# Implied waits left out, mask rows as two row tiles, the quantised norm on VectorE, weights prepared in pieces, and a new order

**Trace summary.** How to read it: one execution, slowest core, us unless ns; L and a number is a source line. 1 busy time by engine, 2 the same in 40 slices (tenths; PEclk the granted TensorE clock), 3 DMA queues, 4 the chain that set the end, 5 groups by cost and what they waited for, 6 DMA issues and landing times. The chain is left out here.

```text
span 1400.9 us, 41209 instructions
## 1 busy us (share of the span) xinstructions
PE 1213.6 (87%) x12884; PEld 877.0 (63%) x12884; DVE 1075.5 (77%) x3314; ACT 1054.6 (75%) x3778; POOL 763.0 (54%) x532
## 2 busy tenths in 40 slices
PE   1688989999899999989998999989899999989876
PEld 1566666666666666666666666666666666666642
DVE  4458778878878887887788788878878887888862
ACT  1458877887887788788778878877887887788752
POOL 1455565565556556555655665565566556556620
PEclk9879999999999999999999999999999999999986
DMA  2000000000000000000000000000000000000000
GB/s 79 8 13 9 17 11 14 15 15 7 15 15 11 11 15 15 7 15 15 13 9 15 15 7 15 15 13 9 15 15 8 15 15 15 7 15 11 10 3 6
DMA packets 42417, 19.51 MB, mean 14 GB/s; under 512 B 6853, under 2 KB 41991, under 8 KB 42378
## 3 DMA queue, kind: packets, MB, share of 16 engines
q1 hardware_dynamic: 40938, 18.20, 4.6%
q10 hardware_dynamic: 1440, 0.83, 0.2%
HBM read 14.82 MB, written 4.19 MB: 14 GB/s over the span
## 5 line engine op out<-in xcount | busy, mean ns | idle before, releaser
L358 POOL TENSOR_TENSOR z_P<-b_O,b_cf 128x2560 f32<-128x2560 f32 x64 | 290.8, 4543 | 5.3 <-POOL b_cf L346 0.4
L339 POOL TENSOR_TENSOR b_VP<-b_wv,b_GX 128x2560 f32<-128x2560 f32 x64 | 286.7, 4479 | 5.0
L324 POOL TENSOR_TENSOR a_xb<-xin,a_bv 128x128 f32<-128x128 f32 x64 | 29.1, 455 | 428.4 <-DVE x L946 428.4
L499 ACT ACTIVATE c_E<-bank,c_max 128x64 f32<-128x64 f32 x1024 | 234.0, 425 | 1.3 <-DVE c_max L978 1.3
L606 PE MATMUL bank<-W1K,d_XP 128*128 128x512 f32 x384 | 189.0, 630 | 0.0
L381 ACT ACTIVATE b_O<-bank 128x260 f32<-128x260 f32 x128 | 42.6, 384 | 127.6 <-PE bank L606 127.6
L480 ACT ACTIVATE b_E<-bank,b_max 128x64 f32<-128x64 f32 x512 | 117.1, 423 | 7.3 <-DVE b_max L973 7.3
L606 PEld LDWEIGHTS bank<-W1K,d_XP 128*128 128x128 f32 x384 | 70.0, 196 | 79.7 <-issue 79.7
L954 DVE TENSOR_TENSOR b_cmp<-bank,b_GX 128x64 f32<-128x64 f32 (+3 forms) x256 | 56.0, 223 | 58.9 <-ACT b_GX L381 58.8
L986 DVE TENSOR_TENSOR z<-z_P 128x1280 f32<-128x1280 f32 x64 | 98.2, 1535 | 0.0
L317 POOL TENSOR_TENSOR ln_r<-ln_v,halfneg 128x3 f32<-128x3 f32 x68 | 58.7, 863 | 62.1 <-DVE ln_v L925 54.9
(11 more groups left out here) (178 smaller groups left out, 3475.6 us busy)
## 6 DMA issues: line engine op xcount, KB each, us to landing
cin<-ctx_dram SPq DMA_DIRECT2D x128, 64.0 KB, 1.9
xin<-x_dram SPq DMA_DIRECT2D x64, 64.0 KB, 1.8
out_dram<-y SPq DMA_DIRECT2D x64, 64.0 KB, 1.6
mrow<-mask_dram SPq DMA_DIRECT2D x64, 0.1 KB
w1raw<-w_dram SPq DMA_DIRECT2D x1, 256.0 KB
m_wk<-m_wk_dram ACTq DMA_DIRECT2D x1, 256.0 KB, 3.8
w2raw<-w_dram SPq DMA_DIRECT2D x1, 256.0 KB
m_wq<-m_wq_dram ACTq DMA_DIRECT2D x1, 256.0 KB, 5.4
```

Of the source, the lines that this page charges most:

```text
L339: sig(nc.gpsimd.tensor_tensor(b_VP[:, :, :, :], g, v, ALU.mult), "b_VP")
L358: sig(nc.gpsimd.tensor_tensor(z_P[:, :, :, :], a, c, ALU.mult), "z_ZP")
L499: last = nc.scalar.activation(c_E[:, h, g % J4, g // J4, :], bk[:, g * SEQ:(g + 1) * SEQ], ACT.Exp, bias=c_max[:, h, g:g + 1])
```

**Timings so far.**

| | before |
|---|---|
| median of 3 runs | 1399.74 us (1398.57 to 1402.97) |
| profiled execution | 1403.01 us, span 1400.9 us |
| PE busy | 1213.6 us (87%), 12884 matmuls |
| DVE busy | 1075.5 us (77%) |
| ACT busy | 1054.6 us (75%) |
| POOL busy | 763.0 us (54%) |

**Computes.**

```python
def act_quant(x):
    scale = 127.0 / jnp.clip(jnp.max(jnp.abs(x), axis=-1, keepdims=True), 1e-05)
    return jnp.clip(jnp.round(x * scale), -128, 127) / scale

x = x + _L0_xattn_ref(_layernorm(x), ctx_1024, ctx_1024, ...)           # a_*
x = x + _L0_ffn_ref(_layernorm(x), ...)                                  # b_*, z_*
    # wv = topk_mask(x@Ws, 2) * sigmoid(x@Ws); v = sum_e wv[h,e] * (x@Wv[e]); softmax(q k^T / 8) v
    # out = sum_e topk_mask(x@Wd, 2)[h,e] * attn[h] @ Wo[e]
x = x + _L1_xattn_ref(_layernorm(x), ctx_1024, ctx_1024, mask, ...)      # c_*
    # scores = where(mask, q k^T / sqrt(8), -1e8), 16 heads of 8
x = x + _L1_ffn_ref(_layernorm(x), w1, conv_w, conv_b, w2)               # d_*
    # h = silu(conv1d(bit_linear(x, w1))); bit_linear(h, w2); both inputs through act_quant
```

**Patch.** Waits that another wait of the same part already implies are left out. The mask is loaded into 33 partitions, so that the two mask matmuls use rows 0 and 32. The norm of the d block, its scaling, and the small products b_wv and b_cf move to VectorE; the sigmoid's copy goes. Weights come by four semaphores, and the preparation is spread over parts of the lists. The lists are in a new order, with most lags one higher. The diff, cut:

```diff
-            def b_sigmoid(t, i):        # ScalarE: b_sg = b_th + 1
...
-            def norm(s, tiles, o, done_, free):   # ScalarE: d_xn = x3 * rstd + nmr
...
-            def d_scale(t, i):          # ScalarE
-                need(act, "d_sc", t + 1)
-                need(act, "d_GTs", t)
-                sig(nc.scalar.activation(d0[:, P:2 * P], d_xn[:, :], ACT.Identity, bias=posround[:, :],
-                                         scale=d_s[:, 3:4]), "d_q2")
...
+            def d_norm(t, i):           # VectorE
+                need(dve, "x3_rstd", t + 1)
+                need(dve, "d_GTs", t)
+                b = stat["x3"][i]
+                sig(v.tensor_scalar(d0[:, P:2 * P], x3[i][:, :], b[:, 6:7], b[:, 9:10], ALU.subtract, ALU.mult), "d_xn")
+
+            def d_scale(t, i):          # VectorE
+                need(dve, "d_sc", t + 1)
+                sig(v.tensor_scalar(d0[:, P:2 * P], d0[:, P:2 * P], d_s[:, 3:4], ROUND, ALU.mult, ALU.add), "d_q2")
...
-                masked = c_ng[:, :].rearrange("p (b k) -> p b k", b=2).unsqueeze(2).broadcast_to([1, 2, J4, SEQ])
-                for bk in (c0, c1):
-                    mm(bk[:, :].rearrange("p (b j k) -> p b j k", b=2, j=J4), onesb[0:1, :], masked, True, False)
+                for q, bk in ((0, c0), (32, c1)):
+                    masked = c_ng[q:q + 1, :].rearrange("p (b k) -> p b k", b=2).unsqueeze(2)
+                    mm(bk[:, :].rearrange("p (b j k) -> p b j k", b=2, j=J4), onesb[q:q + 1, :],
+                       masked.broadcast_to([1, 2, J4, SEQ]), True, False)
...
             run(pool, [
-                (3, b_vgates), (3, b_vprod), (1, a_bias), (5, c_bias_add), (2, ln_pow), (3, b_coef), (3, z_prod),
-                (5, rstd_x3)], {2: late})
+                (-1, first), (5, rstd_x3), (4, c_bias_add), (2, b_vprod), (0, a_bias), (1, ln_pow), (1, late),
+                (2, z_prod)])
...
             run(act, [
-                (5, d_scale), (2, b_ks), (1, a_exp), (5, d_xt), (4, c_exps0), (2, b_exp), (4, c_exps1), (2, b_pt),
-                (1, a_pt), (4, c_pt0), (3, z_t), (3, c_masks), (4, c_pt1), (5, d_tanh), (2, b_os), (4, c_ot),
-                (0, a_xt), (1, b_norm), (-1, a_norm), (3, c_norm), (1, b_xt), (3, c_xt), (0, a_qkvs), (1, b_gxs),
-                (3, c_qs), (5, d_gt), (1, b_tanh), (3, c_vs), (1, b_qs), (1, b_sigmoid), (4, d_norm)])
+                (2, b_qs), (2, b_ks), (0, a_norm), (5, d_xt), (4, c_exps0), (2, b_exp), (4, c_exps1), (2, b_pt),
+                (1, a_pt), (4, c_pt0), (3, z_t), (4, c_pt1), (5, d_tanh), (2, b_os), (4, c_ot), (0, a_xt),
+                (1, b_norm), (3, c_norm), (1, b_xt), (0, a_qkvs), (3, c_xt), (1, b_gxs), (5, d_gt), (1, b_tanh),
+                (3, c_masks), (3, c_qs), (3, c_vs), (0, a_exp)])
...
             run(pe, [
-                (3, c_turnp0), (1, b_turnp), (2, z_turn), (0, a_mix), (3, c_turnp1), (2, z_down), (3, c_values),
-                (1, b_values), (3, c_turno), (-1, a_turn), (3, c_down), (0, b_turn), (-1, a_proj), (2, c_turn),
-                (0, b_gatevals), (2, c_proj), (-1, a_scores), (4, d_turng), (0, b_queries), (0, b_keys),
-                (4, d_down), (2, c_scores), (3, d_turn), (0, b_scores), (-1, a_turnp), (3, d_hidden)], {-1: late_sums, 0: late_taps, 1: late_rest, 2: late_end})
+                (4, c_turnp0), (3, z_turn), (4, late_end), (4, c_turnp1), (1, a_mix), (3, z_down), (3, late_rest),
+                (4, c_values), (2, b_values), (4, c_turno), (0, a_turn), (0, first), (2, late_taps), (4, c_down),
+                (1, b_turn), (0, a_proj), (3, c_turn), (1, b_gatevals), (5, d_turng), (0, a_scores),
+                (0, late_sums), (3, c_proj), (1, b_queries), (1, b_keys), (3, c_scores), (4, d_turn), (5, d_down),
+                (1, b_scores), (0, a_turnp), (4, d_hidden), (1, b_turnp)])
...
             run(dve, [
-                (2, b_maxes), (-1, bn_x), (3, z_sum), (2, b_vsum), (3, z_end), (1, a_end), (3, bn_x2), (1, bn_x1),
-                (4, c_recips), (-1, aggr_x), (3, aggr_x2), (1, aggr_x1), (4, c_normalise), (1, ln_vareps),
-                (5, d_silu), (2, b_recips), (1, ln_negmean), (5, d_gabsmax), (4, c_end), (4, bn_x3), (5, d_grsc),
-                (4, aggr_x3), (4, vareps_x3), (5, d_grcp), (5, d_gcoef), (5, d_gscale), (1, b_compare),
-                (3, c_spread), (1, b_ranks), (4, nmr_x3), (1, b_masks), (4, d_absmax), (4, d_rsc), (4, d_rcp),
-                (0, a_max), (5, d_end), (4, d_unscale), (3, c_max0), (3, c_max1), (0, a_recip)], {-1: late_sums, 0: late_quant, 1: late_copies, 2: late_rest})
+                (2, b_maxes), (4, c_max1), (3, z_sum), (2, b_vsum), (3, z_end), (-1, bn_x), (1, a_end), (3, bn_x2),
+                (4, c_recips), (1, bn_x1), (3, aggr_x2), (-1, aggr_x), (1, aggr_x1), (4, c_normalise),
+                (1, ln_vareps), (5, d_silu), (2, b_recips), (1, ln_negmean), (2, b_coef), (3, late_rest),
+                (0, late_sums), (5, d_gabsmax), (-1, first), (5, d_grsc), (4, c_end), (4, bn_x3), (5, d_grcp),
+                (5, d_gscale), (4, aggr_x3), (1, late_taps), (2, late_copies), (4, vareps_x3), (1, b_compare),
+                (0, a_max), (0, late_scales), (1, b_ranks), (3, c_spread), (1, b_masks), (4, d_norm),
+                (1, b_vgates), (4, d_absmax), (4, d_rsc), (4, d_rcp), (4, d_scale), (4, d_unscale), (3, c_max0),
+                (0, a_recip), (5, d_gcoef), (5, d_end)])
```

More of the change, by code:

```diff
@@ L27 @@
 R1, J4 = 4, H1 // 4
+MR = 32 + 1
 VW = HD + 1
@@ L44 @@
 LOOP_FROM, LOOP_TO = (LAG_MAX + 3) // 2 * 2, (TILES + LAG_MIN) // 2 * 2
-SETUP_FIRST = 4
-SETUP_SUMS, SETUP_BIAS = SETUP_FIRST + 4, SETUP_FIRST + 13
+SETUP_LN, SETUP_FIRST, SETUP_SUMS = 1, 4, 8
+SETUP_BIAS = SETUP_SUMS + 1
 SETUP_Q = SETUP_BIAS + 8
-SETUP_V = SETUP_Q + TAPS * HC + TAPS + 2
+SETUP_V = SETUP_Q + TAPS * HC + 5 + TAPS + 2
 LN = (("x", 2), ("x1", 0), ("x2", -2))
@@ L110, in moe_transformer @@
         convb = sb("convb", [3, HID])
-        cb_hi, cb_mid, cb_lo = (sb(n, [3, HID], BF16) for n in ("cb_hi", "cb_mid", "cb_lo"))
-        cb_r1, cb_r2, cb_s1, cb_s2 = (sb(n, [3, HID]) for n in ("cb_r1", "cb_r2", "cb_s1", "cb_s2"))
+        cb_h, cb_h2 = sb("cb_h", [3, HID], BF16), sb("cb_h2", [3, HID], BF16)
+        cb_nr, cb_low = sb("cb_nr", [3, HID]), sb("cb_low", [3, 1])
         CB = sb("CB", [3, HID], BF16)
@@ L118, in moe_transformer @@
         cin1 = [sb(f"cin1_{i}", [P, D]) for i in range(2)]
-        mrow = [sb(f"mrow{i}", [1, TOK], U8) for i in range(2)]
+        mrow = [sb(f"mrow{i}", [MR, TOK], U8) for i in range(2)]
         x1 = [sb(f"x1_{i}", [P, D]) for i in range(2)]
@@ L138, in moe_transformer @@
         b_K = sb("b_K", [P, J0, TOK])
-        b_th, b_sg, b_wv = (sb(n, [P, NG]) for n in ("b_th", "b_sg", "b_wv"))
+        b_th, b_wv = (sb(n, [P, NG]) for n in ("b_th", "b_wv"))
         b_cmp = sb("b_cmp", [P, 2 * H0, E, E - 1])
@@ L216, in step, with once, run @@
                     part(t, (par + lag) % 2)
-        def run(eng, program, after={}):
+        def once(t):
+            return not isinstance(t, int) or t > 0
+        def run(eng, program):
             assert all(LAG_MIN <= lag <= LAG_MAX for lag, _ in program)
@@ L229, in run @@
                 step(program, n, n % 2)
+        a_weights = [
+            (a_wq[:, :], w["a_wqT"]), (a_wk[:, :], w["a_wkT"]), (a_wv[:, :], w["a_wvT"]),
+            (a_bq[:, :], w["a_bq"]), (a_bk[:, :], w["a_bk"]),
+            (a_bv[:, :], w["a_bv"].broadcast_to([P, P]))]
         first_weights = [
@@ L235, in moe_transformer @@
             (c_bq[:, :], w["c_bq"])]
[L236 to L239, removed]
+        b_weights = [
             (m_wg[:, 0:NG], w["m_ws"]), (m_wg[:, NG:2 * NG], w["m_wd"]),
@@ L257, in _, with first, late @@
         def _(sp):
-            for dst, src in first_weights:
-                sp.dma_start(dst, src).then_inc(w_first, 16)
-            def late():
+            def first(t, i):
+                if once(t):
+                    return
+                for dst, src in first_weights:
+                    sp.dma_start(dst, src).then_inc(w_first, 16)
+                for dst, src in b_weights:
+                    sp.dma_start(dst, src).then_inc(w_b, 16)
+            def late(t, i):
+                if once(t):
+                    return
                 for dst, src in late_weights:
@@ L283, in _ @@
             run(sp, [
-                (-1, load), (2, load1), (5, store)], {-1: late})
+                (-1, load), (-1, first), (2, load1), (0, late), (5, store)])
             for i in range(2):
@@ L298, in _, with first, late @@
                 pool.wait_ge(zeroed, n + 1)
-            pool.wait_ge(w_in, 16 * len(weights))
-            def late():
+            def first(t, i):
+                if once(t):
+                    return
+                pool.wait_ge(w_a, 16 * len(a_weights))
+            def late(t, i):
+                if once(t):
+                    return
                 pool.wait_ge(setup_v, SETUP_BIAS)
@@ L366, in _ @@
             run(pool, [
```

(115 more changed lines are left out.)

129 lines of the change are left out of this document (12 added, 117 removed).

**After the run.** Change in run time: -6.1%.

| | before | after |
|---|---|---|
| median of 4 runs | 1399.15 us (1398.1 to 1402.97) | 1313.93 us (1312.77 to 1315.11) |
| ratio | | 0.9387 (95% interval 0.937 to 0.9405) |
| span of the profiled execution | 1400.9 us | 1311.5 us |

A forecast was written before the change was run, and what follows sets the result against it. No engine full, but a ring of waits on in-order engines; 0.5 + 0.2 + about 0.3 less 0.3 is 0.7 us per tile, times 64 about 45 us, plus about 5 us at the start: 1350 us, range 1305 to 1392.

The forecast's parts named there:

- d_q about 0.5 us earlier by the move to VectorE: At d_turn: norm and scaling on VectorE bring d_q about 0.5 us earlier in the tile, not more, behind c_spread.
- The z sum is not what ends the later wait: At z_turn: bn_x behind the z sums removes VectorE's 0.64 us wait, but z_turn waits 0.90 us for b_PT's copy.
- Mask rows, 0.2 us per tile: The two mask matmuls on TensorE take 0.60 us; on two row tiles they may overlap, about 0.2 us less.
- The waits that others imply, nothing: In the engines' lists: waits that others imply were already satisfied, so leaving them out was given nothing.
- The start, 5 us: First 30 us: weights in pieces, x loaded first and preparation spread over steps should give about 5 us.
- The 0.3 us for ScalarE's earlier queue: ScalarE loses about 1.2 us of work per tile, d_turng stands earlier, exponentials come sooner: about 0.3 us gained.
- The 0.3 us charged for bn_x in the chain to the norms: On VectorE, bn_x now inside the chain from z_end to the norms gives about 0.3 us back per tile.
- The other side: VectorE as the limit: VectorE, with 0.9 us more per tile, paces every tile: 0.4 us per tile more, about 1425 us; chance of slower 0.09.

**Why the prediction was right, and where its sum was not.**

**The main cause.** The kernel before moved at the pace of a ring that each tile goes through. TensorE transposes d_q, the quantised row block of the d block (d_turn); ScalarE copies it, computes the exponentials and copies b_PT, the transposed attention weights of the b block; TensorE transposes the z sums (z_turn); VectorE and GpSimd make the norms; TensorE transposes the normalised rows of the b block (b_turn), projects and scores, up to the next d_turn. In that ring TensorE waited 0.56 us per tile for d_q, which came through two hops to ScalarE. The change puts the norm and the scaling of d_q on VectorE, and it moves bn_x, VectorE's statistics of the next tile of x, behind the z sums, so that these do not stand behind a load. These two edits alone made the kernel before 30.8 us faster. With the norm and scaling back on ScalarE and all else as after, the kernel took 1364.5 us instead of 1313.9, and TensorE waited 0.82 us per tile for d_q. So this is the largest part of the gain, between 31 and 51 of 85 us by these two measures. It is not that large alone: the move of norm and scaling without that of bn_x gave the kernel before 13.5 us.

**d_q about 0.5 us earlier by the move to VectorE: right.** In the kernel before with only this move d_turn came 0.43 us earlier behind z_turn (13.41 instead of 13.84 us, means of the steps from 500 to 1100 us).

**"The z sum is not what ends the later wait": the step that failed.** The prediction took it that z_turn would go on waiting for ScalarE's copy of b_PT, and not for the z sums, wherever bn_x stood. It was read from the trace before, where z_turn waited 0.90 us for b_PT, and it was true there only. When d_q comes earlier, VectorE reaches bn_x earlier, and bn_x waits for a load that SyncE issues only behind the store of the result y. With the norm and scaling moved alone in the old kernel, bn_x waited 1.78 us in the step shown (1.41 in the mean, 0.81 before), the z sums stood behind it, and z_turn waited 1.42 us for them. In that run y also stood behind d_q, so the load was issued 0.8 us later behind d_turn; the two causes of the longer wait were not tried apart. With bn_x moved behind the z sums as well the old kernel took 1366.75 us, 30.8 us less than before, against 13.5 us. With bn_x put ahead again in the kernel after, it took 1437.6 us, slower than the kernel before: 1.95 us per tile, of which TensorE's idle time is 1.49 and its lower clock 0.47 us. TensorE now waited some 2 us per tile at z_turn, its clock fell to 1.2 GHz soon after that wait in about every fourth step (granted clock 0.50 there), and the same matmuls took 2.00 instead of 1.15 us. So the place of bn_x, which the prediction counted as a wait without value and 0.3 us of loss in the chain, is what lets the other gains through. The parts are not a sum: putting them back one at a time costs 50.6, 123.7, 16.4, 14.4, 11.8 and 8.6 us, 225 us together.

**Mask rows, 0.2 us per tile: right.** With both matmuls on one row the kernel took 1328.3 us, 14.4 us more, 0.18 us per tile. The two matmuls take 0.39 us on two rows and 0.60 on one. The Trainium skill, TensorEngine Tiling (Array Packing), section Tiling Modes, has it that "Different tiles can execute LdWeights and Matmul in parallel"; the trace agrees, 0.39 instead of 0.60 us.

**The waits that others imply, nothing: wrong.** With some 80 of them put back the kernel took 1330.3 us, 16.4 us more. VectorE's three short bn_aggr, part of the chain that leads to the norms, and the step to the instruction behind them took 0.75 instead of 0.56 us (medians), with no wait for another engine in those rows. The Trainium skill, VectorE: DVE Perf Modes, section The DRAIN you can't avoid, reports eight copies in the same time with a semaphore after each as with one after the last. No run here repeats that. What was put back here are waits on other parts' semaphores, in the lists of all engines.

**The start, 5 us: mis-sized.** With the old start in the kernel after it took 1325.8 us, 11.8 us more. The first transpose of the first tile came 3.9 us earlier with x loaded ahead of the first weights (8.9 instead of 12.8 us), and the lead grew to 12.3 us at the first d_q. How much of the growth belongs to the preparation spread over the lists and how much to the engines no longer waiting for all weights was not tried apart.

**The sum.** Forecast were 45 us in the steady part and 5 us at the start, 1350 us. The traces show 73 us and 17 us: 1.16 instead of 0.7 us per tile. Two terms of the sum did not appear. The 0.3 us for ScalarE's earlier queue should have shown between d_turn and z_turn, where ScalarE works, and that stretch takes 6.47 instead of 6.55 us; ScalarE's work fell by 0.83 us per tile (1054.6 to 1001.2 us), not by 1.2. The 0.3 us charged for bn_x in the chain to the norms did not come either: b_turn comes 5.91 us after z_turn instead of 5.97. That the two cancel in the sum is luck. What the sum lacks is the waits (0.24 us) and the place of d_down, the four matmuls of the d block that now run behind d_turn, where TensorE waits for b_PT anyway: ahead of it they cost 8.6 us, 0.12 us per tile.

**The other side: VectorE as the limit.** Its share went from 77% to 86%, 90% in the middle of the span, and the tile got shorter all the same; the waits that went from its list (1.16 us, 0.64 us) were more than the work that came, 0.78 us per tile.

**What stays open.** The move of norm and scaling gave 13.5 us in the old order, 30.8 us with bn_x, and its loss cost 50.6 us in the new order. Most of the last 20 us is that the new order would wait longer for d_q, 0.82 instead of 0.56 us: as an estimate 0.26 us in 63 steps, 16 us. The 30.8 us and the four smaller parts put back one by one (16.4, 14.4, 11.8 and 8.6 us) make 82.0 of the 85 us. That they come so near does not prove the shares, as the one was measured in the old kernel and the others in the new. The move of bn_x without that of the norm, the small products moved to VectorE and the rest of the order were not tried by themselves.

**What to carry to other kernels.**

In a ring of in-order engines, ask of every wait that you remove which instruction then stands first in its queue, and what that one waits for: an early instruction that waits for a load can take back most of the gain, and moving it behind work that was ready cost nothing that shows here. Put a short dependent chain on one engine if that engine has idle time where the chain runs. A wait that another wait implies still cost time here, on a chain of short instructions; leave it out, and start the first tile's loads ahead of weights that it does not need yet.

**What was unexpected of the hardware.**

Waits that others imply had a price: some 80 of them in the lists made a tile 0.24 us longer, and three VectorE instructions of 0.16 us each took 0.62 instead of 0.42 us together (medians). One VectorE instruction that needs a load of 64 KB, 1.8 us from its issue to its landing, cost 1.95 us per tile when it stood ahead of sums that did not need it, although the DMA engines were busy 5% of the time. A quarter of that, 0.47 us, was not the wait: in about every fourth step TensorE's clock fell to 1.2 GHz for some 7 us soon after the wait, with a granted clock of 0.50.
